# A layer with selection, convolution and recurrence on 8 cores: both ends reordered, and the choose blocks with four token tiles side by side

### What does this kernel compute?

```python
xn = layernorm(x)
# recurrent part
gate, xa = split(xn @ w_in.T)                 # 2 x 1024 rows of weights
xc = causal_conv4(xa) + b_conv                # depthwise, 4 taps
forget, inp = split(xc @ w_gates.T + b_gates)
alpha = exp(-8 * softplus(forget_base) * sigmoid(forget))
u = sqrt(1 - alpha**2 + 1e-6) * sigmoid(inp) * xc
h[t] = alpha[t] * h[t-1] + u[t]
s = (gelu(gate) * h) @ w_out.T
# choice of one of 8 linear layers for each output channel and token
logits = xn @ sel_w.T                         # 8 x 1024 rows
comp = xn @ comp_w.T + comp_b                 # 8 x 1024 rows
g = silu(comp[argmax(logits)])
out = x + s * g
```

### What does the change do?

Three things. At the start: mean and variance come from sums of `xT` and its squares, added on VectorE and ScalarE, and a matmul with a constant matrix, in place of `bn_stats` on a second copy `xN`; the units of `xa` and `gate` are ordered so that 36 instead of 48 weight blocks are loaded, over groups of tiles (0), (0, 1), (1, 2), (1, 2, 3), (2, 3), (3), with four banks. The convolutions stand one after every third unit of the choose blocks, and no longer ahead of them. At the end: the recurrence loads `xc` again instead of adding it up from its two parts, results are stored from ScalarE's queue, and the loads of `g` and `x` for the output have eight buffers each instead of four. In the choose blocks a unit's four groups run side by side in four of eight banks, and each weight chunk is used by four matmuls in a row.

```diff
-for _tiles in ((0,), (1,), (2, 3)):
-    for _m in range(8):
-        UNITS.append(("xa", 0, _m, _tiles, _m))
-    for _m in range(8):
-        UNITS.append(("gate", 0, _m, _tiles, 8 + _m))
+for _kind, _ms, _tiles in (("xa", range(8), (0,)), ("gate", range(4), (0,)),
+                           ("gate", range(4, 8), (0, 1)), ("gate", range(4), (1, 2)),
+                           ("xa", range(8), (1, 2, 3)), ("gate", range(4, 8), (2, 3)),
+                           ("gate", range(4), (3,))):
+    for _m in _ms:
+        UNITS.append((_kind, 0, _m, _tiles, _m + (8 if _kind == "gate" else 0)))
...
+    BANK.append(_g % (4 if _u < U_SC else 8 if _u < U_W2[0] else 6))
...
+            def spread(u):
+
+                tensor.wait_ge(p_b2, u + 1)
+                r = u % NB
+                for k in range(KC):
+                    for n, b in enumerate((b1[r], b2[r])):
+                        for g in range(GBEG[u], GEND[u]):
+                            t = GROUPS[g][1]
+                            if k == 0 and n == 0 and PREV[g] is not None:
+                                tensor.wait_ge(*evicted(PREV[g]))
+                            x = operands(u, t)[n]
+                            last = tensor.matmul(pg[BANK[g]][:, :], b[:, k * P:(k + 1) * P],
+                                                 cols(x, k), start=(k == 0 and n == 0),
+                                                 stop=(k == KC - 1 and n == 1))
...
+            def ln_sums(t):
+
+                for k in range(1, KC):
...
+                    vector.tensor_tensor(S1P, S1P, HB(c), OP.add).then_inc(v_s1, 1)
+                    vector.wait_ge(a_sq, c + 1)
...
+                    vector.tensor_tensor(S2P, S2P, SQ(k), OP.add).then_inc(v_s2, 1)
...
+            def ln_step(g):
+
+                for t, at in ((1, 2), (2, 12), (3, 22)):
+                    n = g - at
+                    if 0 <= n < 4:
+                        ln_sq(t, *((0, 3), (3, 5), (5, 7), (7, 8))[n])
+                    if n == 3:
+                        ln_copy(t)
+                    if n == 4:
+                        ln_rstd(t)
+                    per = (0, 2, 3, 4)[t]
+                    for k in range(per * (n - 6), min(per * (n - 5), KC)):
+                        if k >= 0:
+                            ln_x1(t, k)
...
+                    if e >= 1:
                         store_ev(e - 1)
+                    ln_step(g)
...
-                xr = pg[6 + r % 2][:, :]
+                ut, y = pg[6][:, :], pg[7][:, :]
...
-                vector.scalar_tensor_tensor(xr, f32(cols(q1[tt], k)), S - 1.0,
-                                            f32(cols(q2[tt], k)), OP.mult,
-                                            OP.add).then_inc(v_xr, 1)
...
+                vector.wait_ge(d_xc[r % 2], 16 * (r // 2 + 1))
                 vector.wait_ge(v_ut, r + 1)
-                vector.tensor_tensor(SI(j), SI(j), xr, OP.mult).then_inc(v_u, 1)
+                vector.tensor_tensor(SI(j), ut, XC(r), OP.mult).then_inc(v_u, 1)
...
-            for c in range(4 * KC):
-                conv(c)
...
             for u in range(U_SC, U_W2[0] - 1):
                 if UNITS[u][0] == "sel":
                     compare(u)
                 elif UNITS[u][2] > 0:
                     for t in range(NT):
                         choose(u, t)
+                c, late = divmod(u - U_SC - 6, 3)
+                if late == 0 and 0 <= c < 32:
+                    conv(c)
...
+            def store_out(h, m):
+                for tt in range(2):
+                    q = 16 * h + 2 * m + tt
+                    t = 2 * h + tt
+                    scalar.wait_ge(v_o2, q + 1)
+                    scalar.dma_start(out=rows(outT, m, t * TT, (t + 1) * TT), in_=OX(q),
+                                     ).then_inc(d_out[q % 8], 16)
```

More of the change, by code:

```diff
@@ L79 @@
 GBEG = [0] + GEND[:-1]
+G_SC = GBEG[U_SC]
+BANK = []
+for _g, (_u, _t) in enumerate(GROUPS):
+    BANK.append(_g % (4 if _u < U_SC else 8 if _u < U_W2[0] else 6))
+PREV = []
+for _g in range(len(GROUPS)):
+    _p = [_h for _h in range(max(0, _g - 8), _g) if BANK[_h] == BANK[_g]]
+    PREV.append(_p[-1] if _p else None)
+FIRST = {}
+for _u in range(U_SC):
+    for _t in UNITS[_u][3]:
+        FIRST.setdefault(_t, _u)
 EV = {}
@@ L85 @@
 NEV = len(EV)
-CONV = ([(0, _k) for _k in range(8)]
-        + [(1, _k) for _k in range(8)]
-        + [(_t, _k) for _k in range(8) for _t in (2, 3)])
+CONV = [(_t, _k) for _t in range(NT) for _k in range(8)]
 def build():
@@ L122, in build @@
         selbd = sb("selbd", [P, 64])
[L123 to L128, removed]
+        meanw = sb("meanw", [P, P])
         bcs = sb("bcs", [P, KC])
@@ L140, in HB, with SQ, XS @@
         def HB(c):
[L141 to L145, removed]
+            return slot(c % 16)
         def EVS(e):
             return slot(16 + e % NE)
-        DGR, DGM = w0[:, 0:TT], w0[:, TT:2 * TT]
+        def SQ(k):
+            return slot(19 + k % 2)
+        S1S, S2S = w0[:, 0:TT], w0[:, TT:2 * TT]
+        S1P, S2P = pg[4][:, :], pg[5][:, :]
+        def XS(c):
+            return pg[6 + c % 2][:, :]
         def XL(c):
-            return sm[:, 768 * (c % 2):768 * (c % 2) + 515]
+            lo = 14 * TT + 768 * (c % 2)
+            return sm[:, lo:lo + 515]
         def PC(c):
-            return slot(3 + c % 2)
+            return slot(8 + c % 2)
         def M(t):
@@ L192, in GG, with XC, OG, OX @@
             return slot(16 + r % 2)
[L194 to L198, removed]
+        def XC(r):
+            return slot(18 + r % 2)
+        def OG(q):
+            return slot(q % 8)
+        def OX(q):
+            return slot(8 + q % 8)
         d_w = [sem(f"d_w{i}") for i in range(NW)]
         d_wz, d_vec = sem("d_wz"), sem("d_vec")
-        d_xn = [sem(f"d_xn{i}") for i in range(4)]
-        d_hb = [sem(f"d_hb{i}") for i in range(12)]
+        d_hb = [sem(f"d_hb{i}") for i in range(16)]
         d_ev = [sem(f"d_ev{i}") for i in range(NE)]
@@ L209, in build @@
         d_pca = sem("d_pca")
-        d_pc = [sem(f"d_pc{i}") for i in range(4)]
+        d_pc = [sem(f"d_pc{i}") for i in range(3)]
         d_gg = [sem("d_gg0"), sem("d_gg1")]
-        d_g = [sem(f"d_g{i}") for i in range(4)]
-        d_x = [sem(f"d_x{i}") for i in range(4)]
-        d_out = [sem(f"d_out{i}") for i in range(4)]
+        d_xc = [sem("d_xc0"), sem("d_xc1")]
+        d_g = [sem(f"d_g{i}") for i in range(8)]
+        d_x = [sem(f"d_x{i}") for i in range(8)]
+        d_out = [sem(f"d_out{i}") for i in range(8)]
         mm, t_ln = sem("mm"), sem("t_ln")
-        a_init, a_b1, a_lnv, a_rs, a_x1 = (sem("a_init"), sem("a_b1"), sem("a_lnv"),
-                                           sem("a_rs"), sem("a_x1"))
+        a_init, a_b1 = sem("a_init"), sem("a_b1")
+        a_s0, a_sq, a_sc, a_m2 = sem("a_s0"), sem("a_sq"), sem("a_sc"), sem("a_m2")
+        a_lnv, a_r, a_x1 = sem("a_lnv"), sem("a_r"), sem("a_x1")
         a_ev, a_c0, a_cmp, a_silu = sem("a_ev"), sem("a_c0"), sem("a_cmp"), sem("a_silu")
@@ L283, in load_w @@
                                    in_=wall[row * P:(row + 1) * P, :]).then_inc(d_wz, 16)
[L285 to L289, removed]
             def load_hb(c):
                 t, k = divmod(c, 8)
[L293 to L296, removed]
+                if c >= 16:
+                    sync.wait_ge(v_xs, c - 15)
                 sync.dma_start(out=HB(c), in_=rows(xT, k, t * TT, (t + 1) * TT),
-                               ).then_inc(d_hb[c % 12], 16)
+                               ).then_inc(d_hb[c % 16], 16)
             def load_xl(c):
@@ L302, in load_xl @@
                 if c == 0:
-                    sync.wait_ge(v_xn, 8 * NT)
+                    sync.wait_ge(v_xs, 8 * NT)
+                    for s in range(NE):
+                        sync.wait_ge(d_ev[s], 16 * ((NEV - s + NE - 1) // NE))
                 if c >= 2:
@@ L347, in load_gg, with load_xc, load_g @@
                                ).then_inc(d_gg[r % 2], 16)
-            def load_out(q):
+            def load_xc(r):
+                h, q = divmod(r, 16)
+                k, tt = divmod(q, 2)
+                t = 2 * h + tt
+                if r >= 2:
+                    sync.wait_ge(v_u, r - 1)
+                sync.dma_start(out=XC(r), in_=rows(pcD, k, t * TT, (t + 1) * TT),
+                               ).then_inc(d_xc[r % 2], 16)
+            def load_g(q):
                 h, p = divmod(q, 16)
@@ L353, in load_out, with load_x @@
                 if p < 4:
[L354 to L362, removed]
+                    sync.wait_ge(a_e2, 16 * (h + 1))
+                elif p < 8:
+                    sync.wait_ge(v_scan, 16 * (h + 1))
+                else:
+                    sync.wait_ge(v_o2, q - 7)
+                sync.dma_start(out=OG(q), in_=rows(gD, m, t * TT, (t + 1) * TT),
+                               ).then_inc(d_g[q % 8], 16)
+            def load_x(q):
                 h, p = divmod(q, 16)
@@ L365, in store_out @@
```

(191 more changed lines are left out.)

180 lines of the change are left out of this document (66 added, 114 removed).

### What does the profiler show before the change?

One profiled execution on the slowest core, in us unless ns is written; L12 is line 12 of the kernel. 1 busy time (PEld: TensorE's weight loads), 2 busy tenths in 40 slices (PEclk: granted clock), 3 DMA queues, 4 the chain that ended last, 5 costly groups with the idle time before them and its releaser, 6 DMA issues.

```text
span 2617.9 us, 28967 instructions; the slowest of 8 cores (2594.4 to 2617.9 us)
## 1 busy us (share of the span) xinstructions
PE 2408.7 (92%) x10256; PEld 1970.7 (75%) x10256; DVE 994.6 (38%) x1312; ACT 634.5 (24%) x860; POOL 664.7 (25%) x279
## 2 busy tenths in 40 slices
PE   5789959999999999999999999999999989755986
PEld 3568747888888888888888888888888868644865
DVE  5667662322221221232222223133222227831684
ACT  2443111112112112111211211211121136511650
POOL 2443232222212222222221222222222123211321
PEclk8779979999999999999999999999999999867998
DMA  8666871111111111111111101111112123354236
GB/s 228 192 217 187 199 188 48 46 40 45 41 41 57 33 49 45 45 41 41 49 41 41 57 33 49 49 41 41 41 49 73 49 85 100 102 175 129 78 100 201
DMA packets 85535, 220.14 MB, mean 84 GB/s; under 512 B 9488, under 2 KB 9616, under 8 KB 85392
## 3 DMA queue, kind: packets, MB, share of 16 engines
q1 hardware_dynamic: 71568, 193.11, 24.7%
q10 hardware_dynamic: 13824, 25.17, 3.1%
HBM read 176.30 MB, written 41.94 MB: 83 GB/s over the span
## 4 chain that ended last, share of the span: by engine, by line
PE 71%; DVE 10%; DMA 10%; issue 3%; ACT 2%; SPq 1%; POOL 1%; DVEq 0%; ACTq 0%; POOLq 0%
PE pg L489 36%; PE pg L491 35%; DMA sm<-xaD 3%; DMA w<-wall 2%; DMA outT<-sm 2%; DVE sm L935 2%; DVE sm L866 2%; DVE sm L942 1%; DMA sm<-gD 1%; DVE sm L928 1%; DVE sm L925 1%; DVE q L946 1%; POOL b L789 1%; ACT b L568 1%; DVE pg L920 1%
## 5 line engine op out<-in xcount | busy, mean ns | idle before, releaser
L489 PE MATMUL pg<-q,b 128*128 128x512 f32 x5120 | 2037.5, 398 | 148.4 <-DVE sm L956 57.8
L491 PE MATMUL pg<-q,b 128*128 128x512 f32 x5120 | 2027.8, 396 | 0.0
L489 PEld LDWEIGHTS pg<-q,b 128*128 128x128 f32 x5120 | 984.9, 192 | 374.0 <-issue 168.2
L491 PEld LDWEIGHTS pg<-q,b 128*128 128x128 f32 x5120 | 985.3, 192 | 206.7 <-issue 1.5
L789 POOL TENSOR_TENSOR b<-w,b 128x1024 fp32r<-128x1024 f32 x216 | 531.5, 2464 | 1868.2 <-ACT b L568 1868.2
L568 ACT ACTIVATE b<-w 128x1024 fp32r<-128x1024 f32 x216 | 228.3, 1057 | 922.0 <-PE pg L491 757.7
L904 DVE COPY_PREDICATED sm<-msk,pg 128x512 f32<-128x512 uint8 x224 | 165.2, 737 | 654.3 <-ACT pg L641 654.3
L888 DVE SCALAR_TENSOR_TENSOR msk<-pg,selbd,sm 128x512 uint8<-128x512 f32 x192 | 144.2, 751 | 436.3 <-PE pg L491 436.3
L641 ACT ACTIVATE pg<-pg,vecsb 128x512 f32<-128x512 f32 x224 | 148.3, 662 | 634.4 <-PE pg L491 634.4
L776 POOL TENSOR_TENSOR w<-w,w 128x1024 f32<-128x1024 f32 x56 | 134.8, 2407 | 40.2 <-DMA w<-wall 40.2
L891 DVE SCALAR_TENSOR_TENSOR sm<-pg,selbd,sm 128x512 f32<-128x512 f32 x160 | 118.7, 742 | 0.0
(11 more groups left out here) (51 smaller groups left out, 532.6 us busy)
## 6 DMA issues: line engine op xcount, KB each, us to landing
w<-wall SPq DMA_DIRECT2D x224, 512.0 KB, 3.7
sm<-xT SPq DMA_DIRECT2D x64, 256.0 KB, 6.6
sm<-xN SPq DMA_DIRECT2D x16, 512.0 KB, 6.7
xaD<-sm ACTq DMA_DIRECT2D x32, 256.0 KB, 5.7
ggD<-sm ACTq DMA_DIRECT2D x32, 256.0 KB, 4.4
pcD<-sm SPq DMA_DIRECT2D x32, 256.0 KB, 4.4
gD<-sm ACTq DMA_DIRECT2D x32, 256.0 KB, 2.5
sm<-ggD SPq DMA_DIRECT2D x32, 256.0 KB, 3.8
```

Of the source, the lines that this page charges most:

```text
L489: tensor.matmul(bank[:, :], b1[r][:, k * P:(k + 1) * P], cols(x1, k), start=(k == 0), stop=False)
L491: return tensor.matmul(bank[:, :], b2[r][:, k * P:(k + 1) * P], cols(x2, k), start=False, stop=(k == KC - 1))
```

### How fast was the old version?

| | |
|---|---|
| time, median of 3 | 2623.94 us (2618.08 to 2817.37) |
| the profiled execution: its time, span | 2619.49 us, 2617.9 us |
| TensorE matmul busy (share of the span) | 2408.7 us (92%), 10256 matmuls |
| VectorE, ScalarE, GpSimd busy | 994.6, 634.5, 664.7 us |
| chain that ended last | PE 71%, DVE 10%, DMA 10%, issue 3% |
| weights loaded, 512 KB each | 224, of them 48 for `xa` and `gate` |
| both copies of x: `xT` 64 x 256 KB, `xN` 16 x 512 KB | |

### What did the forecast say?

The prediction took TensorE's matmul pace of 0.226 us as the bound, with stalls on top. Gains of 25 (start), 45 (convolutions), 40 + 15 (output) and 10 (recurrence) sum to 135 us: 2624 - 135 = about 2490 us, range 2400 to 2560.

### Did it help?

New time over old: 0.947, so faster.

| | before | changed |
|---|---|---|
| time, median | 2625.6 us | 2484.93 us (2471.46 to 2495.53) |
| ratio | | 0.947 (95% interval 0.940 to 0.954) |
| span of the profiled execution | 2617.9 us | 2469.9 us |

The changed kernel is 5.3% faster, 139 us by the ratio, and the forecast of 2490 us, 2400 to 2560, holds it.

The account below looks back on a forecast made before the run.

Parts of the forecast that it names:

- Matmul pace as the bound: Whole kernel: TensorE sets the time at 0.226 us a matmul, 2,318 us for the 10,240 main ones; the other 300 are stalls.
- Four matmuls with one weight chunk bring 0: Choose blocks: still one weight load per matmul, pace stays 0.226 us, eight banks cover the burst of evictions; gain 0.
- one chance in six for a shorter pace: Choose blocks: a repeated weight makes the pace 10 ns shorter, another 77 us over 7,680 matmuls; chance one in six.
- Convolutions, 45 of the 49 us lost from 300 to 420: First choose block waited for the convolutions; moved into choose blocks, where DMA is at 0.14, they save 45 of 49 us.
- Dropped transfers, 25 of the 94 us lost in the first 300: Start: transfers pace it at 208 GB/s; dropping x's second copy and 12 weight loads, despite new normalisation steps, saves 25 us.
- Output, 40 + 15 us: Output multiply waits for loads queued behind stores; eight tiles deep, stores elsewhere: 40 of 73 us (2295 to 2435), 15 of tail's 24.
- One VectorE step fewer in the recurrence, 10 us: Recurrence: one VectorE step fewer saves about 10 us.
- the stretch from 420 to 2155: Middle of the kernel before, 420 to 2155 us: loses almost nothing in matmul time.
- The way to no gain that the prediction feared: Squares and sums delay evictions on ScalarE with four banks, load-queue waits hold up output-stage weights; time stays near 2620 us.
- the sum of 135: Whole kernel: 25 + 45 + 40 + 15 + 10 = 135 us gain, giving about 2490 us.

### Why was the prediction right?

The main cause of the gain, 139 us by the ratio, is that TensorE no longer stalls at the two ends of the kernel, and two parts carry most of it. The convolutions, with their transfers, are spread between choose units; that alone, put into the kernel before, took 56 us off its time. And the output's loads are issued earlier and eight deep, with the stores on another queue; with these transfers alone put back as before, the changed kernel took 68 us more. Some 15 us are left for the rest of the change, within the uncertainty of these figures.

**Matmul pace as the bound.** The prediction took 0.226 us a matmul as fixed and counted stalls against it. Right: the new kernel runs 7457 matmuls in 1690 us of the choose blocks, 0.2266 each, and the matmul time lost by this count, 292 us before and 144 after, differs by as much as the spans do.

**Four matmuls with one weight chunk bring 0.** Right. Every one of the 7,680 matmuls still has its own weight load of 188 ns, and with the groups one after another again the kernel took 2488.1 us, against 2484.9, with 7458 matmuls in the same stretch. The one chance in six for a shorter pace did not come up.

**Convolutions, 45 of the 49 us lost from 300 to 420.** Right, in mechanism and size. With the convolutions moved alone the stretch loses nothing, 531 matmuls in place of 314, and the first 300 us keep their 909; the whole time fell by 56 us (47 to 66). With all of them ahead of the choose blocks the changed kernel took 2579.6 us, with one wait of 81.4 us. The prediction did not say how the first choose block waited for them: in the kernel before, 24.8 us of TensorE's waits went to weight blocks that came late behind the convolutions' transfers, and 14.9 to the last of their results being stored.

**Dropped transfers, 25 of the 94 us lost in the first 300.** Too small, and the reason was in part wrong. The trace after loses 59 there, 35 less. The prediction said that transfers pace the start, and counted 12 weight blocks and a copy of x fewer. With the 48 blocks loaded again the kernel took 2480.0 us, no longer than without. The traces show more of the change in the normalisation: TensorE's wait for the statistics of a tile fell from 42.8 to 23.4 us, while a wait for normalised activations of 14.7 us is new. Late weight blocks, 12.2 us when only the convolutions were moved, are down to 2.1, and the dropped copy of x may have a part in that. No run changed the normalisation or that copy alone, so this part is read from the traces and not shown by an experiment.

**Output, 40 + 15 us.** Right in mechanism, and too small. The multiplies at the output waited 118.2 us for loads before, 15.0 after, and 116.3 with the transfers put back, and the sixteen of the first half took 125 us from the first to the last, then 70, and 129. From the gates of the first half to the end TensorE lost 137 us before, 64 after, and 135 with the transfers put back. So nearly all of the gain at this end hangs on the transfers; whether on their depth, their queue or their earlier start is open.

**One VectorE step fewer in the recurrence, 10 us.** Right only together with the transfers. An added step, 26 us of VectorE's time in all, raised the time by 17 us. But with the output's transfers as before, the shorter recurrence is in the kernel and this end still loses 135 us of 137, so by itself it brought next to nothing.

**What the sum missed.** The prediction read the stretch from 420 to 2155 as losing almost nothing. By its own row it loses 14 us, 12 of them at the hand-over from the choose blocks to the gates, and after the change the hand-over loses 21. Four traces with four tiles side by side lose 18 to 22 there, the one with the groups in a row 16, so at most a few us are the price of the common end. ScalarE's wait for the convolution's results, 3.5 us before and 8 after, may be another part; that is not shown. The way to no gain that the prediction feared, evictions held up with only four banks, did not come up: in the start TensorE waits 0.2 us for an eviction.

By the two traces the terms are 35, 49, 73 for the whole end, and -9 for the hand-over, 148 us of span. Forecast were 25, 45, 65 and nothing. That the sum of 135 came so near is partly luck, since terms that were too small met one that was left out.

### What carries over to other kernels?

When one engine runs at a fixed pace, count its instructions per stretch of the trace and turn each stretch into lost time; here this found all of the gain in the two ends and none in two thirds of the span. Work that must be done before the first step of a long stage can stall the engine that sets the time, directly and by the transfers that stand ahead of the next loads in the queue; spread over the stage, the same work cost nothing that the trace shows. A load whose buffer must first be stored is worth giving more buffers, an earlier start and another queue for the stores; here the three together were worth 68 us. Fewer bytes are worth little in a stretch whose waits end with computed values: 6.3 MB fewer at the start changed nothing here.

### What did the runs show of the hardware?

Four matmuls in a row with the same weights are not faster than four with changing weights, as compiled here: one weight load each, 0.2266 us apart either way. The Trainium skill (TensorE: Matmul & The Clock Gate, section Back-to-back issue gap) gives 131 ns sustained and 216 ns isolated for 512 columns. The trace does not agree: with fp32r operands, 7457 matmuls in 1690 us at a granted clock of 1.00 are 226.6 ns apart, and the measurement decides.

A stall can cost more than its own length. At the hand-over of the kernel before TensorE waits 8.0 us, and loses 12. After the stall its timeline has matmuls 0.43 us apart, at the lower of the two clock levels (1.2 GHz; the granted clock of 2130 to 2140 is 0.54), and then 0.23 us apart at the higher (2.4 GHz; 1.00 from 2150 to 2190):

```profile
2138.14 0.63 PE L489 MATMUL pg<-q,b 128*128 128x512 f32 x1
2138.57 0.63 PE L491 MATMUL pg<-q,b 128*128 128x512 f32 x1
...
2144.12 0.39 PE L489 MATMUL pg<-q,b 128*128 128x512 f32 x1
2144.35 0.39 PE L491 MATMUL pg<-q,b 128*128 128x512 f32 x1
```

The same shows in windows in which TensorE is busy all the time: with the extra recurrence step, 2300 to 2400 holds 410 matmuls at a granted clock of 0.90, where 100 us at 1.00 hold 443. So the lost times above can hold some of the slower clock beside the waits themselves.
